# Stacking the bf16 parts of a causal attention from SBUF to SBUF, with smaller first loads, skipped scores and a new instruction order

**Trace summary.** The page is one execution under the profiler, slowest core; times in us unless marked ns, Lnnn a source line. Parts: engine busy times, 40 slices in busy tenths (PEclk is TensorE's granted clock), DMA queues, the critical chain, the costliest instruction groups (busy, mean ns, idle before and its releaser), DMA issues.

```text
span 109.3 us, 2427 instructions; the slowest of 8 cores (106.7 to 109.3 us)
## 1 busy us (share of the span) xinstructions
PE 97.9 (90%) x775; PEld 69.9 (64%) x775; DVE 80.9 (74%) x204; ACT 67.6 (62%) x196; POOL 38.2 (35%) x48
## 2 busy tenths in 40 slices
PE   5969379999794999899996899999999999999991
PEld 2323224456593898677892749456798589978990
DVE  1547999999689727899988779989997853434531
ACT  3103254389867846632840999997999998148420
POOL 4293406629540000958202048050330610941200
PEclk9999999999999669999999999999999999999999
DMA  2999999449896500000000010400000020000002
GB/s 68 199 278 301 331 302 333 143 130 158 143 204 126 107 0 6 0 0 0 0 6 0 7 44 4 96 9 0 3 0 3 0 54 6 0 0 0 0 6 60
DMA packets 5343, 8.54 MB, mean 78 GB/s; under 512 B 871, under 2 KB 3695, under 8 KB 5231
## 3 DMA queue, kind: packets, MB, share of 16 engines
q1 hardware_dynamic: 5331, 8.39, 30.5%
HBM read 6.46 MB, written 0.85 MB: 67 GB/s over the span
## 4 chain that ended last, share of the span: by engine, by line
PE 61%; DVE 18%; ACT 11%; issue 7%; ACTq 0%; DVEq 0%
PE ps L1180 43%; PE acc L1180 10%; ACT pw L868 5%; PE ps L1282 5%; DVE ss L1015 2%; DVE rs L1050 2%; PE ps L1255 2%; DVE qk L1045 2%; ACT pm L905 2%; DVE wmx L1072 2%; PE ps L1332 1%; DVE wgd L986 1%; DVE gl L1116 1%; DVE xT L971 1%; ACT bdq L847 1%
## 5 line engine op out<-in xcount | busy, mean ns | idle before, releaser
L1180 PE MATMUL ps<-Wf,xs 128*128 128x512 f32 (+1 forms) x36 | 17.4, 607 | 1.4 <-DVE rs L1050 0.7
L868 ACT ACTIVATE pw<-ps,wmx 128x128 f32<-128x128 f32 x40 | 14.1, 370 | 3.9 <-DVE wmx L1072 3.8
L1180 PE MATMUL ps<-cb 128*128 128x128 bf16 (+2 forms) x58 | 12.8, 246 | 0.4 <-ACT va L776 0.4
L1135 DVE TENSOR_REDUCE mmx<-ps 128x1 f32<-128x512 f32 (+2 forms) x20 | 11.6, 629 | 0.2
L578 POOL TENSOR_TENSOR qk<-qk,rn 128x512 f32<-128x512 f32 x7 | 7.7, 1105 | 11.3 <-DVE rn L1032 11.3
L634 POOL TENSOR_TENSOR pw<-pw,wrec 128x512 f32<-128x512 f32 x5 | 5.2, 1041 | 18.0 <-DVE wrec L1081 17.9
L853 ACT ACTIVATE sq<-ps 128x512 f32<-128x512 f32 x11 | 6.6, 600 | 7.4 <-PE ps L1180 4.7
L1180 PEld LDWEIGHTS ps<-kT,bdq 128*128 128x128 f32 x80 | 10.5, 193 | 0.9 <-issue 0.5
L1180 PE MATMUL acc<-spin 128*128 128x512 bf16 x32 | 9.9, 465 | 1.2 <-DVE spin L922 1.2
L1180 PE MATMUL ps<-kT,bdq 128*128 128x128 f32 x80 | 10.6, 276 | 0.3 <-DVE kT L594 0.3
L566 POOL TENSOR_TENSOR qk<-qk,rs 128x512 f32<-128x512 f32 x5 | 6.3, 1269 | 10.5 <-DVE rs L1050 8.0
(11 more groups left out here) (126 smaller groups left out, 217.7 us busy)
## 6 DMA issues: line engine op xcount, KB each, us to landing
lay<-in_layers SPq DMA_DIRECT2D x2, 789.0 KB, 9.9
ve<-va SPq DMA_DIRECT2D x8, 128.0 KB, 2.7
Wf<-in_wqkv SPq DMA_DIRECT2D x3, 256.0 KB, 5.6
Wf<-in_wqkv SPq DMA_DIRECT2D x1, 768.0 KB, 9.5
stk<-spill SPq DMA_DIRECT2D x6, 128.0 KB, 4.5
stq<-spill SPq DMA_DIRECT2D x6, 96.0 KB, 4.1
rq<-in_rope SPq DMA_DIRECT2D x1, 512.0 KB, 6.5
spill<-part SPq DMA_DIRECT2D x3, 128.0 KB
```

The lines of the kernel that those rows point to most:

```text
L868: act.activation(pw[:, b, w, c, :], src[:, P * c:P * c + P], ACT.Exp, bias=wmx[:, b, k:k + 1], accum_out=wsum[:, b, k:k + 1])\
L1135: dve.tensor_reduce(mmx[:, hs[0]:hs[-1] + 1, I - TILE0], src, AX.X, ALU.max, negate=True)\
L1180: return pe.matmul(o, a, b, start=start, stop=stop)
```

**Timings so far.**

| what | value |
|---|---|
| time, two runs | 110.79 and 123.52 us, median 117.15 us |
| profiled execution, its own time | 111.15 us |
| its span, slowest core (core 6) | 109.3 us (cores from 106.7 to 109.3) |
| TensorE matmuls (PE) | 97.9 us busy, 90% |
| VectorE (DVE) | 80.9 us, 74% |
| ScalarE (ACT) | 67.6 us, 62% |
| GpSimd (POOL) | 38.2 us, 35% |
| DMA | 8.54 MB, 5343 packets |
| chain that ended last, by engine | PE 61%, DVE 18%, ACT 11%, issue 7% |

**Reference program.**

```python
xn = layernorm(x)
# main attention: 8 heads of 16, causal over all 512 positions, plus a rank-1 "geo" score term
q, k, v = split_heads(xn @ Wqkv)                       # 3 x (8 heads, 16)
scores = q @ k.T / 4 + head_scales * (q[:3] . dirs) * (k[:3] . dirs)
main = softmax(causal(scores)) @ v @ Wout
# second branch: 2 layers of window attention (8 heads of 64, window 64, look back one window) and an MLP
for l in range(2):
    h = shift_token(y); q, k, v = h @ wqkv[l]          # y starts as xn
    q, k = rotary_xpos(l2norm(q) * qs, l2norm(k) * ksc)
    y = y + local_attention(q, k, v) @ wo
    y = y + gated_gelu_mlp(layernorm(shift_token(y)))
out = x + main + y
```

**Modification.**

- The columns of q and k of the main `Wqkv` are reordered on the host to (d, head). A part then has its partitions in the order (d, head), and each "get" copies it from SBUF straight into the stacks. The DRAM buffer and the "put" steps are gone.
- The first load holds the first x tile and the fp32 identity (128 KB in place of x of 256 KB and three constant matrices of 192 KB). q and k weights of the first layer are one load of 512 KB in place of two of 256 KB. The rope factors are split into those of the first tile and the rest, and the first go ahead of `Wm`. The row statistics of x become steps of the order (`stat`).
- `mmax` of the first query tile takes only the keys of its own tile: four heads in one unit, where there were two units of two heads over 256 keys. `mexp` and `mpv` of the first key tile take only the last 192 queries, not 320, with two heads in one unit, and come second in the accumulation.
- Window scores of the half-filled tile of the second layer take 64 keys, not 128.
- The operand of the `warm` matmuls is one column, broadcast to 512. `ORDER` is another list.

```diff
-KMAX = KPAD + 1
+KMAX = KPAD + 2
 def max_units(g):
-            + [([h, h + 1], 1), ([h + 2, h + 3], 1)])
+            + [([h, h + 1, h + 2, h + 3], 1)])
+def max_keys(I):
+    return slice(0 if I > TILE0 else P, P * (I + 1))
 def exp_units(g):
-    return ([([h + i], 0) for i in range(4)] + [([h + i], 1) for i in range(4)]
+    return ([([h + i], 1) for i in range(4)] + [([h, h + 1], 0), ([h + 2, h + 3], 0)]
             + [([h, h + 1], 2), ([h + 2, h + 3], 2), ([h, h + 1, h + 2, h + 3], 3)])
 def first_query(J):
-    return max(PAD, P * J)
+    return OWN if J == 0 else max(PAD, P * J)
-NMU, NEU = 10, 11
+NMU, NEU = 9, 9
+KEYS_IN_TURN = (1, 0, 2, 3)
+    stack_rows[:2] = 0
+    stack_rows[1, :, :P] = NEG
+    stack_rows[-1, :, OWN:] = 0
...
-            sp.dma_start(xtok[:, :, :], x).then_inc(s_x, 16)
-            sp.dma_start(cf[:, :, :], consts).then_inc(s_first, 16)
-            for w in range(2):
-                sp.dma_start(Wf[:, 0, INNER * w:INNER * (w + 1)], wqkv[0, :, INNER * w:INNER * (w + 1)])\
-                    .then_inc(s_wf[w], 16)
+            sp.dma_start(xid[:, :, :], x_first).then_inc(s_first, 16)
+            sp.dma_start(Wf[:, 0, 0:2 * INNER], wqkv[0, :, 0:2 * INNER]).then_inc(s_wf[0], 16)
+            sp.dma_start(xtok[:, :, :], x).then_inc(s_x, 16)
             sp.dma_start(sm[:, :], small).then_inc(s_small, 16)
+            sp.dma_start(rqa[:, :], rope_first).then_inc(s_rope, 16)
             sp.dma_start(Wm[:, :], Wqkv).then_inc(s_main, 16)
-            sp.dma_start(rq[:, :], rope).then_inc(s_rope, 16)
-            sp.dma_start(Wf[:, 0, 2 * INNER:3 * INNER], wqkv[0, :, 2 * INNER:3 * INNER]).then_inc(s_wf[2], 16)
+            sp.dma_start(Wf[:, 0, 2 * INNER:3 * INNER], wqkv[0, :, 2 * INNER:3 * INNER]).then_inc(s_wf[1], 16)
+            sp.dma_start(rqb[:, :], rope).then_inc(s_rope_rest, 16)
             sp.dma_start(cb[:, :, :].bitcast(U16), masks).then_inc(s_masks, 16)
+            sp.dma_start(cf[:, :, :], consts).then_inc(s_consts, 16)
...
-            def spill_out(w, p, ready):
+            def stack(w, p, ready):
                 sp.wait_ge(ready, w + 1)
-                c0 = FIRST_COL[w]
-                sp.dma_start(spill[w, p, :, :, c0:T].rearrange("d h n -> h d n"), part[:, w, p, c0:T])\
-                    .then_inc(s_spill[w][p], 16)
-
-            def spill_in(w, p):
-                sp.wait_ge(s_spill[w][p], 16)
                 c0 = FIRST_COL[w]
                 for r_, term in enumerate(TERMS):
                     if term[w] == p:
-                        sp.dma_start((stq, stk)[w][MD * r_:MD * (r_ + 1), :, :], spill[w, p, :, :, c0:T])\
+                        sp.dma_start((stq, stk)[w][MD * r_:MD * (r_ + 1), :, :], part[:, w, p, c0:T])\
                             .then_inc(s_stk, 16)
...
-                        mm(acc[:, :], spin[:, 0:P], spin[:, :])
+                        mm(acc[:, :], spin[:, :], spin[:, 0:1].to_broadcast([P, 512]))
...
+                    if packed(n):
+                        o = o[:, 0:NP * WIN]
+                        mm(o, identb, cb[:, WIN1:WIN1 + 1, WIN:P].to_broadcast([P, NP, WIN]), True, False)
...
+                        if packed(n):
+                            i = mm(o[:, WIN * c:WIN * c + WIN], bdq[:, n % 2, c, w, :, :].rearrange("p a i -> p (a i)"),
+                                   kT[:, c, NTW, :], False, c == NP - 1)
+                            continue
```

More of the change, by code:

```diff
@@ L138, in first_query @@
 def first_query(J):
-    return max(PAD, P * J)
-NMU, NEU = 10, 11
+    return OWN if J == 0 else max(PAD, P * J)
+NMU, NEU = 9, 9
 NPM = 8
-UNITS_OF_J = [range(0, 4), range(4, 8), range(8, 10), range(10, 11)]
+KEYS_IN_TURN = (1, 0, 2, 3)
+UNITS_OF_TURN = [range(0, 4), range(4, 6), range(6, 8), range(8, 9)]
 ORDER = """
-warm 0 12, put 0 0, xn 0, warm 1 4, xT 0, xn 1, xT 1, geo, qkv 0 0, xcopy 0, xcopy 1, sums 0, qkv 0 1, mqkv 0,
-clear, rot 0 0, put 1 0, log 0, qkv 0 2, put 0 1, put 0 2, tables 0, get 0 0, rot 0 1, mqkv 1, newton 0,
@@ L154 @@
[L154 to L173, removed]
@@ L174 @@
-outx 1, mscale 1, mlp 1 1 0, out0 0, mlp 1 1 1, mlp 1 1 2, out0 1, out 0, out 1
+stat 0, clear, get 0 0, warm 1 4, xn 0, xT 0, qkv 0 0, get 1 0, xcopy 0, tables 0 0, stat 1, geo, warm 0 12,
+get 0 1, xn 1, get 0 2, rot 0 0, xcopy 1, xT 1, rot 0 1, sums 0, add 0 0, add 0 1*, qkv 0 1, tables 0 1,
+qkv 0 2, norm 0 0, v 0, mqkv 0, warm 2 5, add 1 0, newton 0, rot 1 0, log 0, qkv 1 0, sums 1, norm 0 1,
+qkv 1 1, rot 1 1, mqkv 1, newton 1, mqkv 2, get 1 1, add 1 1*, split 0, ropeT 0 0, warm 3 4, qkv 1 2, log 1,
@@ new lines @@
+qkv 2 0, ropeT 0 1, rot 2 0, rot 2 1, norm 1 0, norm 1 1, qkv 2 1, split 1, get 1 2, v 1, score 0 1, add 2 0*,
+ropeT 1 0, ropeT 1 1, add 2 1, warm 4 2, sums 2, weights 0 1*, exp 0 1, norm 2 0, qkv 2 2, log 2, score 1 0,
+exp 1 0, norm 2 1, bias 0, newton 2, score 1 1, v 2, wT 0 1*, warm 5 5, exp 1 1, ropeT 2 0, weights 1 0, pv 0,
+weights 1 1, exp 2 0, ropeT 2 1*, wT 1 0*, wT 1 1*, score 2 0, mmax 0 0, pv 1, weights 2 0*, score 2 1,
+exp 2 1, mmax 0 1, mmax 0 2, mmax 0 3, weights 2 1*, wo 0 0, mmax 0 4, wT 2 0, fold 0, mmax 0 5, mmax 0 6,
@@ new lines @@
+centre 0 0, wT 2 1, mmax 0 7, var 0 0, mmax 0 8, pv 2, mmax 1 0, rstd 0 0, mmax 1 1, mmax 1 2, tables 1 0,
+mmax 1 3, wo 0 1, mlp 0 0 0, tables 1 1, mlp 0 0 1, mlp 0 0 2, centre 0 1, mmax 1 4, mmax 1 5, w2 0 0,
+mmax 1 6, var 0 1, mmax 1 7, mmax 1 8, qkv 3 0, v 3, rstd 0 1, qkv 3 2, add 3 0, qkv 4 0, mmaxT, sums 3,
+rot 3 0, mlp 0 1 0, mlp 0 1 1, add 4 0, mlp 0 1 2, log 3, bias 1, qkv 4 1, add 4 1, rot 4 0, w2 0 1, mexp 0 0,
+mexp 0 1, norm 3 0, mexp 0 2, rot 4 1, norm 4 0, sums 4, v 4, qkv 4 2, norm 4 1, mexp 0 3, mexp 0 4, add 5 0,
@@ new lines @@
+qkv 5 0, mexp 0 5, qkv 5 1, log 4, mexp 0 6, newton 3, sums 5, newton 4, log 5, mpv 0 0, rot 5 0, mexp 0 7,
+mexp 0 8, ropeT 3 0, mpv 0 1, mpv 0 2, mpv 0 3, mexp 1 0, rot 5 1, mexp 1 1, mcopy 0, newton 5, mexp 1 2,
+norm 5 0, mexp 1 3, ropeT 4 0, ropeT 4 1*, mexp 1 4, exp 3 1, score 3 1, add 5 1*, mpv 1 0, mexp 1 5,
+ropeT 5 0, norm 5 1*, weights 3 1*, score 4 0, ropeT 5 1*, score 4 1, weights 4 0*, score 5 0, wT 3 1*,
+score 5 1, exp 4 0, exp 4 1, weights 4 1*, v 5*, weights 5 0*, exp 5 0, weights 5 1, qkv 5 2, exp 5 1, wT 4 0,
@@ L175 @@
+pv 3, mpv 1 1, mexp 1 6, wT 4 1*, fold 1, wT 5 0*, mexp 1 7, wT 5 1, mden 0, pv 4, pv 5, wo 1 0, wo 1 1,
+centre 1 0, mexp 1 8, mscale 0, rows, centre 1 1, var 1 0, mpv 1 2, mpv 1 3, mcopy 1, var 1 1, rstd 1 0,
+mden 1, rstd 1 1, mlp 1 0 0, mlp 1 0 1, mlp 1 0 2, mscale 1, outx 0, mlp 1 1 0, mlp 1 1 1, out0 0, outx 1,
+mlp 1 1 2, out0 1, out 0, out 1
 """
@@ L202, in units @@
                          "outx", "bias", "mmax", "mmaxT", "mexp", "mden"))
-IDENT, CENTRE, DEN = range(3)
+CENTRE, DEN = range(2)
 IDENTB, CAUS, CAUST, WIN1, WINE, WINF = range(6)
@@ L213 @@
 N_LAYER = NP * D + 2 * HID + NCH * D
-N_ROPE = 4 * NTW * FD + DEPTH * 2 * FD
+N_ROPE_FIRST, N_ROPE = (4 * tiles * FD + 2 * FD for tiles in (1, NTW - 1))
 def bf16_bits(a):
@@ L225, in constants @@
     k, n = np.arange(P)[:, None], np.arange(P)[None, :]
-    f32[IDENT] = m[IDENTB] = k == n
+    m[IDENTB] = k == n
     f32[CENTRE] = (k == n) - 1.0 / D
@@ L275, in build @@
         acc = ctx.enter_context(nc.psum_tensor("acc", [P, 512], F32))
-        spill = nc.dram_tensor("spill", (2, 3, MD, MH, T), BF16, kind="Internal").ap()
         cf = sb("cf", [P, N_F32, P])
         cb = sb("cb", [P, N_BF16, P], BF16)
-        identf, identb = cf[:, IDENT, :], cb[:, IDENTB, :]
+        identb = cb[:, IDENTB, :]
+        xid = sb("xid", [P, 2, D])
+        identf = xid[:, 1, :]
         Wm = sb("Wm", [P, 3 * D])
@@ L298, in build @@
         W2 = lay[:, :, NP * D + 2 * HID:N_LAYER].rearrange("p l (c n) -> p l c n", c=NCH)
-        rq = sb("rq", [P, N_ROPE])
-        rp = rq[:, 0:4 * NTW * FD].rearrange("p (w t d) -> p w t d", w=4, t=NTW)
-        qs = rq[:, 4 * NTW * FD:N_ROPE].rearrange("p (l w d) -> p l w d", l=DEPTH, w=2)
+        rqa = sb("rqa", [P, N_ROPE_FIRST])
+        rqb = sb("rqb", [P, N_ROPE])
+        rps = [a[:, 0:n - 2 * FD].rearrange("p (w t d) -> p w t d", w=4, d=FD)
+               for a, n in ((rqa, N_ROPE_FIRST), (rqb, N_ROPE))]
+        qs = [a[:, n - 2 * FD:n].rearrange("p (w d) -> p w d", w=2) for a, n in ((rqa, N_ROPE_FIRST), (rqb, N_ROPE))]
         rt = sb("rt", [P, DEPTH, 4, NTW, FD])
         pk = sb("pk", [P, 3, FD])
-        xtok = sb("xtok", [P, NT, D])
+        xtok = sb("xtok", [P, NT - 1, D])
         xres = sb("xres", [P, N_SLICES, D])
@@ L361, in build @@
         yo = sb("yo", [P, N_SLICES, D])
-        spin = sb("spin", [P, 512], BF16)
+        spin = sb("spin", [P, P], BF16)
         s_spin = sem("filler_operand")
         s_first = sem("first_in")
+        s_consts = sem("consts_in")
+        s_rope_rest = sem("rope_rest_in")
         s_main = sem("main_in")
@@ L368, in build @@
         s_rope = sem("rope_in")
-        s_wf = [sem(f"win_qkv_in{w}") for w in range(3)]
+        s_wf = [sem("win_qk_in"), sem("win_v_in")]
```

(95 more changed lines are left out.)

39 lines of the change are left out of this document (21 added, 18 removed).

**Forecast.** TensorE was taken to bound most of the span, with ScalarE beside it late in layer two, and loads and VectorE the opening. Gains of 2.0, 2.3 and 0.5 us sum to 4.8 us, from 111.2 to 106.4 us, range 103.0 to 110.0.

**Outcome.** Change in run time: -5.6%.

The changed kernel takes 104.8 us (median of 11), against 112.05 us for the kernel before, timed beside it. Some executions of each ran at a clock held lower on a whole die; over the others the ratio is 0.944, with a 95% interval from 0.939 to 0.950: 6.2 us less than about 111.0 us. Its profiled execution has a span of 102.6 us on the slowest core, where the kernel before had 109.3 us.

What follows compares the result with a forecast made beforehand.

Steps and rivals of the forecast that it cites:

- Smaller first loads: Opening, ahead of the first rotation: 1.05 MB must land instead of 1.69 MB, 2.0 us gained, all on the path.
- Skipped scores: Exponentials, maxima, weights times v and narrower scores: less ScalarE, VectorE and TensorE work, 2.3 us of it on the path.
- ScalarE's 1.5 us: Exponentials of the first key tile: eight of 0.444 us become four put at 0.5 us, where ScalarE is full.
- TensorE's 1.9 us: Matmuls of the skipped work: 0.6 us less on weights times v, an estimated 1.3 us from narrower scores.
- The DRAM hop: Stacks, used after 40 us: removing the hop is worth little, perhaps 0.5 us from DMA relief between 25 and 30 us.
- The order: Layer one: no gain counted; named only as possibly stalling TensorE by 7 us if direct copies block the queue.
- The way to lose: Layer one: short-row direct copies occupy the queue, new order stalls TensorE 7 us, 113.5 us; slower by over 2%: chance 0.09.

**Why the time was forecast well and its causes only in part.**

The main cause is the new instruction order, which pays only together with the direct SBUF-to-SBUF copies. With copies, skipped scores and the old loads held fixed, the new order takes the kernel from 110.68 to 106.08 us (ratios 0.999 and 0.956), 4.6 us of the 6.2 us gained. Without the copies it gives nothing: new order, DRAM path, old loads and all scores took 1.018 of the time before. The copies turn that into 0.978, and the skipped scores bring as much again as these two together. The parts, added one after the other, with the ratio to the kernel before:

| kernel | ratio | interval |
|---|---|---|
| new order (with the column numbering and the one-column filler operand) | 1.018 | 1.006 to 1.031 |
| and direct copies | 0.978 | 0.969 to 0.987 |
| and skipped scores | 0.956 | 0.947 to 0.965 |
| and new loads: the change | 0.944 | 0.939 to 0.950 |
| copies and skipped scores in the old order with the old loads | 0.999 | 0.995 to 1.004 |

The forecast was 106.4 us, within 103.0 to 110.0 us, from a gain of 4.8 us; measured were 104.8 us and 6.2 us. Point by point:

- **Smaller first loads, 2.0 us.** The prediction added them up from 0.64 MB less to land ahead of the first rotation, all of it on the path. The opening did get shorter by that much: the first rotation came 2.3 us earlier, 12.37 instead of 14.70 us. But with the loads alone put back the kernel took 106.08 us: 1.3 us. So "all on the path" failed. Two readings were wrong. The normalisation at 7.65 us is that of the last three x tiles; the first had been normalised at 5.52 us. And the matmul at 12.79 us, which the prediction called the first projection, reads the main attention's weights `Wm`; the window branch's first projection had started at 8.99 us, and now starts at 6.87 us.
- **Skipped scores, 2.3 us.** Nearly right: with them alone put back the kernel took 106.80 us, 2.0 us more. In the sum behind it ScalarE's 1.5 us holds (eight of 0.444 us against four of 0.504 us). TensorE's 1.9 us was too much: with the scores computed again it is busy 1.4 us more (96.0 against 94.6 us), and weights times v lost 0.4 us where 0.6 us was forecast. And the size holds only in the new order. In the old one, with the old loads, skipped scores and direct copies together took 0.999 of the time before. TensorE waited there for 2.17 us between 30 and 40 us, against 1.61 us before, and part of what the engines were spared became waiting. Cores at full clock were 1.0 us faster than before, but more cores had a stretch at the lower clock.
- **The DRAM hop, worth little.** This step failed; it was put at 0.5 us. Its argument was that the stacks are first used after 40 us, when transfers are over. That is the old order's use. The new one uses them at 37.6 us, and through DRAM the data is not there yet: with the hop put back TensorE waited 1.0 to 2.9 us at that place on every core, and on the core with 2.9 us its clock then fell to 1.2 GHz, a granted 0.50 from 40 to 45 us. The profile names no releaser of these waits; the times of the store and the reads point to the hop. The changed kernel with the hop put back took 106.35 to 109.58 us, and its cores at full clock took 2.1 us more than without it. With old loads and all scores the copies are worth 1.018 less 0.978, some 4.4 us of 111, each of the two ratios known to about 0.01. The size of the relief was looked for in the load on the DMA engines; it lay in two transfers standing one behind the other. Direct copies land after 4.1 us (into `stk`) and 5.2 us (`stq`), reads from DRAM after 4.1 and 4.5 us, so a read takes about as long as the whole direct copy, and the store, 1.6 or 5.2 us, comes on top.
- **The order.** It had no term in the sum, only a place among the ways to lose. It is worth 4.6 us with the copies there. On cores at full clock it is 2.8 us of these (106.3 us with the old order, 103.4 us with the new); the rest is seen only on cores with a stretch at the lower clock, one of which is the slowest. It closed gaps of TensorE that the trace before showed: 2.17 us idle between 25 and 40 us, on the slowest core, and 2.17 us too with the copies and skipped scores in the old order; 0.26 us after the change, and 0.31 us with the new order and the copies alone. It also loads ScalarE's function table four times in place of six (7.7 us before), as this row of the kernel after has it; what that part is worth was not measured by itself.

```profile
L812 ACT ACT_TABLE_LOAD x4 | 5.1, 1283 | 1.8 <-POOL vl L746 1.7
```

- **The clock.** Not in the sum either. Before, five of eight cores had a mean granted clock of 0.984, on four of them with the low stretch between 30 and 40 us, behind idle time of TensorE; those at full clock ended at 106.7 to 107.5 us, the slowest at 109.3 us. After, all are at 1.000. The metric is the slowest core, and an estimated 1 us of its gain goes with this (5.3 to 5.5 us on cores at full clock, against 6.2 us between the times and 6.7 us between the slowest cores' spans). The Trainium skill, "TensorE: Matmul & The Clock Gate", section "What's actually happening", has the clock gated between these two levels by how busy the engine has lately been. The trace agrees in part: the low rows shown here come behind or on rows with idle time, in the kernel before, in the one through DRAM and in the one with the old order. But idle time did not decide it alone: in the kernel before, core 6 was busy for 4.44 and 3.98 us of the two stretches from 25 us and fell to 0.66 in the next, while core 0, busy for 4.35 and 3.62 us, stayed at 1.00. What decides which core falls stays open.
- **The way to lose** was direct copies with short rows blocking the queue while the new order stalls TensorE, 113.5 us. No such stall is in the trace: nothing is waited for at the stacks. The stall lay on the other side, in the DRAM path under the new order. And the reads from DRAM had rows of 768 bytes for q as well, by the slice `spill[w, p, :, :, c0:T]`; only k's were longer.

So the total came out near partly by luck. The two terms for loads and skipped scores, 2.0 and 2.3 us, measured 1.3 and 2.0 us, 1.0 us less together, and the 0.5 us for the hop stood where 2.9 us of the 6.2 us were left, which the order and the copies make between them. The two misses go opposite ways, 1.0 us too much and 2.4 us too little. What each gap closed by the order is worth is not settled; it was changed as one list. The column numbering and the one-column filler operand were not measured by themselves either.

**What to carry to other kernels.**

When a change shortens a transfer and rewrites the order, read the deadline of the transfer from the new order, not from the old trace: a hop that was in time in the old order can be the next stall. Removing work from engines that wait in turn can move little until the order is redone; here skipped scores and direct copies together left the slowest core's time as it was in one order (0.999), and the skipped scores by themselves were worth about 2 us in the other. Where the metric is the slowest of several cores, look at each core's granted clock first, since a short idle spell can cost a second time through it.

**What the runs showed of the hardware.**

- The granted clock fell behind spells in which no single wait was long. In the kernel before, no wait of TensorE between 25 and 40 us was longer than 1.2 us, it was busy 4.44 and 3.98 us of the two stretches of 5 us from 25 us, and the next averaged a clock of 0.66. Core 0 of the same execution was busy 4.35 and 3.62 us of the same two stretches and kept 1.00. A core at a mean clock of 0.984 ended 0.0 to 2.6 us behind those at full clock in that execution. Over the comparable executions of the kernel before, the cores at 0.984 took 108.6 us on average and those at full clock 107.2 us.
- The same order of loads can cost or gain with the order of the instructions. The old instruction order took 110.68 us with the old loads and 113.99 us with the new ones, 3.3 us more; the new instruction order took 106.08 and 104.8 us, 1.3 us less.
- Copies from SBUF to SBUF with rows of 1024 bytes (128 KB, into `stk`) and 768 bytes (96 KB, into `stq`) landed about as late as the reads from DRAM that they replace: 4.1 and 5.2 us against 4.5 and 4.1 us before. From kernel to kernel the medians of the direct copies went from 3.4 to 6.3 us.
